# Masking the q scores on two thirds of their columns, moving a cast to ScalarE, and more filler products ahead of the first expert

**Profile.** The page is one execution under the profiler, slowest core; times in us unless marked ns, Lnnn a source line. Parts: engine busy times, 40 slices in busy tenths (PEclk is TensorE's granted clock), DMA queues, the critical chain, the costliest instruction groups (busy, mean ns, idle before and its releaser), DMA issues. The chain is left out here.

```text
span 747.8 us, 22799 instructions
## 1 busy us (share of the span) xinstructions
PE 676.6 (90%) x9058; PEld 580.7 (78%) x9058; DVE 534.6 (71%) x1464; ACT 413.4 (55%) x864; POOL 349.4 (47%) x365
## 2 busy tenths in 40 slices
PE   7789889899999898999987888799999999999995
PEld 6557668677777686777775765499999999999994
DVE  6767658988889889888785556457776577775662
ACT  3326657666667676666674561255664565654550
POOL 5303104446344354454443341235677666776656
PEclk8858999999999999999999789889999999999998
DMA  7934995856165263571543433475666666676411
GB/s 203 248 89 125 270 213 164 238 168 181 60 178 142 88 184 95 165 196 49 151 142 113 142 127 120 137 258 167 206 208 227 209 216 219 193 242 196 132 48 45
DMA packets 99051, 122.57 MB, mean 164 GB/s; under 512 B 8973, under 2 KB 87912, under 8 KB 98962
## 3 DMA queue, kind: packets, MB, share of 16 engines
q1 hardware_dynamic: 79186, 92.88, 42.2%
q0 software_dynamic: 6656, 17.89, 6.4%
q10 hardware_dynamic: 13120, 10.55, 5.5%
HBM read 64.31 MB, written 28.45 MB: 124 GB/s over the span
## 5 line engine op out<-in xcount | busy, mean ns | idle before, releaser
L868 ACT ACTIVATE p_t<-bank 128x512 f32<-128x512 f32 x128 | 76.2, 596 | 78.3 <-PE bank L674 78.1
L1682 DVE SCALAR_TENSOR_TENSOR h_l<-bank,h_h 128x320 fp32r<-128x320 f32 x128 | 62.3, 487 | 74.1 <-ACT h_h L1643 69.6
L1255 POOL TENSOR_TENSOR parts<-rest,parts 128x512 bf16<-128x512 f32 x32 | 37.3, 1164 | 98.1 <-DVE parts L930 98.1
L1564 PE MATMUL bank<-h_h,w_h 128*128 128x320 f32 x256 | 80.5, 314 | 1.9 <-DVE h_l L1682 0.7
L1564 PE MATMUL bank<-xt_h,w_h 128*128 128x320 f32 x256 | 80.6, 315 | 1.4 <-DVE xt_l L1677 1.4
L1564 PE MATMUL bank<-xt_h,w_l 128*128 128x320 f32 x256 | 80.3, 314 | 0.0
L1564 PE MATMUL bank<-xt_l,w_h 128*128 128x320 f32 x256 | 80.2, 313 | 0.0
L1564 PE MATMUL bank<-h_l,w_h 128*128 128x320 f32 x256 | 79.1, 309 | 0.0
L1564 PE MATMUL bank<-h_h,w_l 128*128 128x320 f32 x256 | 79.1, 309 | 0.0
L1076 DVE TENSOR_REDUCE nmx<-bank 128x4 f32<-128x384 f32 x128 | 66.4, 548 | 13.9 <-PE bank L641 13.4
L832 ACT ACTIVATE bank<-mask_k 128x512 f32<-128x512 bf16 x126 | 75.6, 600 | 0.7
(11 more groups left out here) (260 smaller groups left out, 1915.0 us busy)
## 6 DMA issues: line engine op xcount, KB each, us to landing
q_stack_or_weights<-in_L_ffn_w SPq DMA_DIRECT2D x32, 1024.0 KB, 7.4
q_stack_or_weights<-parts SPq DMA_DIRECT2D x96, 128.0 KB
expert_in<-zero ACTq DMA_DIRECT2D x20, 515.0 KB
k_stack_or_last_rows<-parts SPq DMA_DIRECT2D x48, 128.0 KB, 2.4
k_stack<-parts SPq DMA_DIRECT2D x48, 128.0 KB, 2.4
residual<-expert_in SPq DMA_DIRECT2D x16, 259.0 KB
xin<-in_L_attn_x SPq DMA_DIRECT2D x8, 512.0 KB, 6.1
xg<-expert_in SPq DMA_DIRECT2D x16, 256.0 KB
```

Of the source, the lines that this page charges most:

```text
L868: nc.scalar.activation(p_t[slot % NPT][:, :], S2[slot % 2][:, :], ACT.Exp).then_inc(exp_ready.sem, 1)
L1255: g.tensor_tensor(parts[m][:, 2, :], rest[m % 2][:, :], parts[m][:, 1, :], ALU.subtract).then_inc(p3_ready.sem, 1)
L1564: last = mm(dst, l, r, start=(n == 0), stop=(n == len(terms) - 1))
L1682: v.scalar_tensor_tensor(h_l[:, m, :], UP[m % NU][:, 0:CAP], 0.0, h_h[:, m, :].bitcast(F32), ALU.max, ALU.subtract).then_inc(h_split.sem, 1)
```

**Timings so far.**

| what | value |
|---|---|
| median of 3 runs | 745.99 us |
| the profiled execution's own time, its span | 749.56 us, 747.8 us |
| TensorE busy (share of the span) | 676.6 us (90%) |
| VectorE, ScalarE, GpSimd busy | 534.6, 413.4, 349.4 us |
| a stretch of 45 us in the middle steps (220 to 265 us): TensorE, VectorE, ScalarE, GpSimd busy | 41.20, 38.67, 30.39, 20.21 us |
| TensorE's waits for the row maxima, 70 to 430 us | 13.8 us in 18 waits, the longest 1.6 us |
| granted TensorE clock, share of full speed: 220 to 265, 480 to 482, 484 to 490, 498 to 506 us | 1.00, 1.00, 0.50, 1.00 |

**Task.**

```python
mod = (_silu(c) @ wmod).reshape(8, 6, 1, -1)
h = _layernorm(x) * (1 + ca) + sa                    # x is 8 x 512 x 256
sc = einsum('bhnid,bhnjd->bhnij', Qb, Kw) / sqrt(D)  # 64 queries see 128 keys
sc = where(mask, sc, -inf)                           # (j > i) & (j <= i + W), block 0 sees no keys before it
local = einsum('bhnij,bhnjd->bhnid', softmax(sc), Vw)
GK, GV = pool_to_latents(h @ wgk), pool_to_latents(h @ wgv)   # means of 8 tokens
x = x + ga * (gl * local + gr * remote) @ w_out
h = _layernorm(x) * (1 + cb) + sb
expert_idx = argmax(softmax(h @ gate_w.T)); location = cumsum(one_hot) - 1   # kept where < 320
x = x + gb * prob * (relu(h @ w1[e]) @ w2[e])        # by expert, scattered back
```

**Change tried.** The four masks of a head are added after its 16 score blocks instead of ahead of them, and only on the outer two of the three 32-column thirds of each block; the middle third is masked for the first block alone, by one product more. The second bf16 part of each of the four projections is cast by ScalarE, at the end of slots 2 and 3, and no longer by VectorE. The pooled tokens `hbar` are kept once, and the product that needs them twice is made in two halves. Two small VectorE updates of the row numbers become one. Ahead of expert 0, 13 instead of 8 products that nothing reads are issued, and 5 more behind the transposes of its rows.

```diff
                         r = s1_bank(b, h)
-                        for a in range(P // QB):
-                            mm(r[QB * a:QB * a + QB, 0:NT * SEEN], ident_b[:, QB * a:QB * a + QB], mask_q[:, :, :], start=True, stop=False,
-                               skip_group_check=True)
                         for w in range(S // QB):
                             t, a = divmod(w, P // QB)
-                            last = mm(r[QB * a:QB * a + QB, t * SEEN:(t + 1) * SEEN], q_st[p][0:KS_ROWS, h, w * QB:(w + 1) * QB],
-                                      k_st[p][0:KS_ROWS, h * S + w * QB:h * S + w * QB + SEEN], start=False, stop=(w == S // QB - 1),
-                                      skip_group_check=True)
+                            mm(r[QB * a:QB * a + QB, t * SEEN:(t + 1) * SEEN], q_st[p][0:KS_ROWS, h, w * QB:(w + 1) * QB],
+                               k_st[p][0:KS_ROWS, h * S + w * QB:h * S + w * QB + SEEN], start=(t == 0), stop=False,
+                               skip_group_check=True)
...
+                        mm(r[0:QB, QB:2 * QB], ident_b[:, 0:QB], mask_q[:, 0, QB:2 * QB], start=False, stop=False, skip_group_check=True)
+                        for a in range(P // QB):
+                            last = mm(thirds(r[QB * a:QB * a + QB, 0:NT * SEEN])[:, :, 0:3:2, :], ident_b[:, QB * a:QB * a + QB],
+                                      thirds(mask_q[:, :, :].rearrange("p t j -> p (t j)"))[:, :, 0:3:2, :], start=False,
+                                      stop=(a == P // QB - 1), skip_group_check=True)
                         last.then_inc(s1_full.sem, 1)
...
+                    def second_part(b, m):
+                        act.wait_ge(rest_ready.sem, rest_ready.at(b, m + 1))
+                        nc.scalar.activation(parts[m][:, 1, :], rest[m % 2][:, :], ACT.Copy).then_inc(p2_ready.sem, 1)
+
                     def tail(kind, s, c, slot):
+                        for m, name in enumerate(("A.Q0", "A.K0", "A.Q1", "A.K1")):
+                            if name in SLOT_JOBS[slot] and (s, name) in JOB_AT:
+                                second_part(s + 1, m)
...
-                        dve.wait_ge(rest_ready.sem, rest_ready.at(b, m + 1))
-                        v.tensor_copy(parts[m][:, 1, :], rest[m % 2][:, :]).then_inc(p2_ready.sem, 1)
...
                         for k in range(KD):
-                            chained(v.tensor_reduce(hbar[:, k, 0, :], hT[:, k, :].rearrange("p (n c) -> p n c", c=CH), AX_X, ALU.add),
-                                    hbar_chain, b, k + 1)
-                            v.tensor_copy(hbar[:, k, 1, :], hbar[:, k, 0, :]).then_inc(hbar_ready.sem, 1)
+                            v.tensor_reduce(hbar[:, k, :], hT[:, k, :].rearrange("p (n c) -> p n c", c=CH), AX_X, ALU.add
+                                            ).then_inc(hbar_ready.sem, 1)
...
-                            last = mm(r[:, 0:LD], hbar[:, k, :, :], wgv_s[:, k, :], start=(k == 0), stop=(k == KD - 1))
+                            for i in range(2):
+                                last = mm(r[i * NL:(i + 1) * NL, 0:LD], hbar[:, k, :], wgv_s[:, k, :], start=(k == 0), stop=(k == KD - 1))
...
-                        v.tensor_scalar(to[:, :, ROW_T], rows[:, :, ROW_T], float(S), None, ALU.add)
-                        v.tensor_scalar(to[:, :, ROW_G], rows[:, :, ROW_G], 4.0, None, ALU.add)
+                        v.tensor_tensor(to[:, :, ROW_T:ROW], rows[:, :, ROW_T:ROW], bc(row_step[:, :].unsqueeze(1), [P, NT, 2]), ALU.add)
...
-                    for _ in range(8):
-                        mm(YA[0][:, 0:P], ident[:, :], ident[:, :], start=True, stop=True)
+                    def keep_busy(n):
+
+                        for _ in range(n):
+                            mm(YA[0][:, 0:P], ident[:, :], ident[:, :], start=True, stop=True)
+
+                    keep_busy(13)
                     transpose_rows(0, 0, 0)
+                    keep_busy(5)
                     expert_steps(pe, run)
```

More of the change, by code:

```diff
@@ L263, in adaln_moe_kernel @@
             hT_h, hT_l = sb("hT_h", [P, KD, S], F32R), sb("hT_l", [P, KD, S], F32R)
-            hbar = sb("hbar", [P, KD, 2, NL])
+            hbar = sb("hbar", [P, KD, NL])
             mod_b = sb("mod_b", [P, 2, KD])
@@ L316, in adaln_moe_kernel @@
             turn = sb("turn", [1, 1])
+            row_step = sb("row_step", [P, 2])
             lg = sb("lg", [P, NT, E])
@@ L366, in adaln_moe_kernel @@
             ones_set = sem("ones_rows_set")
-            blanks, N_BLANKS = sem("buffers_blanked"), 16
+            blanks, N_BLANKS = sem("buffers_blanked"), 18
             c_inn, wq_in, wk_in = sem("cond_in"), sem("wq_in"), sem("wk_in")
@@ L380, in rows_head @@
                 return w_.rearrange("p k (g r h) -> p (k g) r h", g=2, r=HD)
-            hbar_chain = sig("hbar_chain", KD)
             gate_chain, mx_chain = sig("gate_chain", 1), sig("max_chain", 8)
@@ L531, in job_GK @@
                         for k in range(KD):
-                            last = mm(r[:, 0:NL], wgk_s[:, k, :], hbar[:, k, 0, :], start=(k == 0), stop=(k == KD - 1))
+                            last = mm(r[:, 0:NL], wgk_s[:, k, :], hbar[:, k, :], start=(k == 0), stop=(k == KD - 1))
                         last.then_inc(ring_full, 1)
@@ L635, in scores_q, with thirds @@
                         r = s1_bank(b, h)
-                        for a in range(P // QB):
-                            mm(r[QB * a:QB * a + QB, 0:NT * SEEN], ident_b[:, QB * a:QB * a + QB], mask_q[:, :, :], start=True, stop=False,
-                               skip_group_check=True)
                         for w in range(S // QB):
                             t, a = divmod(w, P // QB)
-                            last = mm(r[QB * a:QB * a + QB, t * SEEN:(t + 1) * SEEN], q_st[p][0:KS_ROWS, h, w * QB:(w + 1) * QB],
-                                      k_st[p][0:KS_ROWS, h * S + w * QB:h * S + w * QB + SEEN], start=False, stop=(w == S // QB - 1),
-                                      skip_group_check=True)
+                            mm(r[QB * a:QB * a + QB, t * SEEN:(t + 1) * SEEN], q_st[p][0:KS_ROWS, h, w * QB:(w + 1) * QB],
+                               k_st[p][0:KS_ROWS, h * S + w * QB:h * S + w * QB + SEEN], start=(t == 0), stop=False,
+                               skip_group_check=True)
+                        def thirds(ap):
+                            return ap.rearrange("p (t c j) -> p t c j", t=NT, c=SEEN // QB)
+                        mm(r[0:QB, QB:2 * QB], ident_b[:, 0:QB], mask_q[:, 0, QB:2 * QB], start=False, stop=False, skip_group_check=True)
[3 more added lines that the diff above has]
+                                      stop=(a == P // QB - 1), skip_group_check=True)
                         last.then_inc(s1_full.sem, 1)
@@ L1337, in prelude @@
                         g.memset(rows[:, :, ROW_G], -1.0).then_inc(blanks, 1)
+                        g.memset(row_step[:, 0:1], float(S)).then_inc(blanks, 1)
+                        g.memset(row_step[:, 1:2], 4.0).then_inc(blanks, 1)
                         g.memset(oh_after[:, 0:NT - 1, :], 0.0).then_inc(blanks, 1)
```

**Effect.** Run time went up by 0.62%.

The changed kernel takes 750.52 us (median of 9 runs, 747.23 to 755.12) against 745.99 us before (median of 9, 743.5 to 748.89): a ratio of 1.0062, with a 95% interval of 1.0034 to 1.0090. The profiled execution of after took 749.70 us. That of before had taken 749.56 us, 3.57 us above its own median, so the two spans are equal at 747.8 us although the medians are not. The traces therefore serve to compare stretch with stretch, and the sums come from the medians.

A forecast was written before the change was run, and what follows sets the result against it. The prediction took TensorE's own sequence, with its waits for VectorE's row maxima, as the bound. Masks 4 us, VectorE 1 us and fillers 2 us, together about 7 us, gave 739 us, 8 times in 10 between 733 and 744.5 us.

The forecast's parts named there:

- A fifth product costs its columns, about 0.01 us a head: In the q scores, the extra block of 32 columns adds about 0.01 us, leaving 0.05 us saved a head.
- seven middle steps: Attention steps where TensorE has little idle time; 112 heads at 0.05 us saved each make 5.6 us.
- Most of the saving would reach the end (4 of 5.6 us): In the q scores, shorter masks save 5.6 us; as some heads wait for maxima anyway, 4 us is counted.
- VectorE's relief is worth 1 us: VectorE loses four casts of about 0.43 us a batch and small work, mostly in slack; 1 us is counted.
- The casts on ScalarE just fit: In slot 2 the next exponential ends some 1.4 us later, about 264.95 us, before its reader at 265.12 us.
- The forecast of the other side: Exponential misses its reader, TensorE stalls about 1.5 us in seven steps: 752 us; slower by over 0.5% had chance 0.07.
- More filler products give 2 us at expert 0: Ahead of expert 0, added products fill most of 1.45 us idle; a clock staying up gives 2.5 us, 2 counted.

**Why the prediction was wrong.**

**The main cause of the slowdown.** TensorE's program is longer by one product a head, and in the first attention step TensorE then runs out of instructions while the DMA engines are full: it stands for 3.83 us inside a run of products that has no wait, at a DMA share of 1.12 just before, and goes on at half the clock, so that the next eight products take 3.78 us instead of 1.99. The first step took 55.28 us instead of 50.68. One product of 32 columns more a head, put alone into the kernel before, makes that stand (4.57 us) and takes the time from 746.73 to 749.92 us; the new masks alone take it to 750.9. With the masks undone and all else as changed the kernel takes 747.61. With the changed program left as it is and the blocks of zeros moved out of the first step, the stand vanishes and that step takes 50.52 us.

That the missing thing is the instructions is nowhere written in the trace; two counts in it bear it out. First, the stop comes at a number of products and not at a job. Counted from the start of the span, it comes behind product 1224 in the three kernels that have the stand. That is the 46th product of the run in the changed kernel and the 54th in the two others, which have eight products fewer ahead of the run (those of the pooled values). With four mask products a head it comes behind product 1223, which is there the last of the eight behind the run. Secondly, the instructions come in packets of 16 KB on a DMA queue (q8), and TensorE went on 2.5 to 3.3 us after the ninth packet had begun. The table counts both from the beginning of the seventh packet, read from the DMA view and the timeline.

| kernel | stop, us | TensorE at its last product ahead of the stop, us after the 7th packet | 9th packet, us after the 7th |
|---|---|---|---|
| changed | 3.83 | 11.46 | 12.81 |
| before, with the new masks alone | 4.11 | 11.25 | 12.58 |
| before, with one product of 32 columns more a head | 4.57 | 11.35 | 13.59 |
| changed, with the old masks | 1.76 | 13.32 | 12.41 |
| changed, with four mask products | 2.65 | 12.84 | 12.61 |
| changed, zeros in the second step | none | 11.69 (product 1224) | 9.62 |
| changed, zeros earlier in the first step | none | 12.65 (product 1224) | 10.36 |

With the zeros in the second step TensorE needs as long to product 1224 as in the changed kernel (11.69 against 11.46 us), but the packet comes 3.2 us sooner, and nothing stops. In the kernel before the packet comes after 11.34 us, and the stop of 1.18 us there is one for ScalarE. That these packets are TensorE's is concluded from the two counts.

The Trainium skill, "Runtime: NRT & Kernel Launch", section "Instruction fetch mechanics", says that an engine's instructions stream in by 16 KiB blocks over a DMA queue of its own, and that the cost of crossing a block is "mostly hidden". The trace agrees on the way (67 packets and 1.10 MB in queue q8 here, 65 and 1.06 MB before), and on the hiding in the middle steps, where no stop without a releaser is longer than 0.52 us; in the first step, with the DMA engines full, it was not hidden.

Point by point:

- *A fifth product costs its columns, about 0.01 us a head.* This is the step that failed. The prediction took TensorE's own sequence as the price of the masks, 0.05 us saved a head, on 112 heads in "seven middle steps". The program has six; the seventh of that sum is the first step, and there the masks cost 3.2 to 4.2 us (one product more alone, the new masks alone) instead of saving 0.8.
- *Most of the saving would reach the end (4 of 5.6 us).* The saving itself was sized nearly right, 0.04 us a head where two heads follow each other (0.30 for 0.34 us), but less than half of it reached the end: a middle step became some 0.18 us shorter, not about 0.6. With the old masks and all else as changed such a step took 49.70 us, so that of the way from 49.79 to 49.61 us the masks have about half. Over three middle steps TensorE's busy time fell by 1.35 us and their length by 0.60 (before and then after: the stretch and its length, the busy time of TensorE, its weight loads, VectorE, ScalarE and GpSimd with their instructions, the granted clock, the share of the DMA engines and GB/s):

```profile
209.04:358.51 149.47, 138.01 (x2691) 110.29 (x2688) 128.05 (x379) 99.59 (x203) 67.87 (x66) 1.00 0.47 138
```

```profile
211.88:360.75 148.87, 136.66 (x2751) 109.50 (x2748) 120.23 (x358) 105.89 (x214) 67.63 (x66) 1.00 0.47 138
```

The rest became waiting. TensorE's five largest waits in these steps grew from 11.3 to 12.0 us together, of which the wait for the row maxima has 0.2 (5.9 to 6.1). In sum over the span that wait grew by 0.4 us; by the view of waits, before and after (us, times, longest):

```profile
PE bank L637 <- DVE nmx L1076: 14.8, 20, 1.6
```

```profile
PE bank L639 <- DVE nmx L1086: 15.2, 22, 1.3
```

- *VectorE's relief is worth 1 us.* VectorE became 21.0 us less busy (534.6 to 513.6), most of it where nothing waited for it: in the three middle steps above it lost 7.8 us of work, and they became 0.60 us shorter. The merged row update moved the awaited maximum forward by 0.06 to 0.07 us in a middle step (it began 0.21 us behind the reciprocal ahead of it before, and 0.14 or 0.15 us after), which is at most 0.5 us over the steps.
- *The casts on ScalarE just fit.* This held: the delayed exponential ended at 267.55 us and its reader began at 267.78, a margin of 0.23 us where 0.17 was forecast. The forecast of the other side built on this exponential missing its reader; slower came true by another way.
- *More filler products give 2 us at expert 0.* The added products do fill the idle time (0.34 us left of 1.45), and where the clock was low behind the old fillers the gain has the size forecast. But the clock there was not low each time. The first 21 products of expert 0 took 5.76 us in the trace of before, 4.72 us in that of the kernel with one product more, and 3.40 us with the new masks alone, at granted clocks of 0.50, 0.59 and 1.00 over the first 4 us; all three have the 8 old fillers and the idle time of 1.45 us. In the five traces with the new fillers they took 3.39 or 3.40 us at 1.00. So the fillers gave 0 to 2.4 us an execution; what they give in the median is not shown.

What stays open: the changed kernel without the added masks is still 0.21% above before (1.0002 to 1.0039), and with four mask products 0.34% (1.0008 to 1.006). In their traces, one of each, the first step takes 51.90 and 50.40 us, against 50.68 before, so that the longer stop (1.76 and 2.65 us for 1.18) can be the reason in the first kernel at most. The longer stops would fit a program still longer by 26 other calls (two more for each batch's pooled values, ten more fillers), though most of these come late; that was not tried alone.

**What to carry to other kernels.**

An instruction has a price beyond its columns: in a long unrolled program look for the places where an engine stands with no releaser, and at the DMA share there, before adding even a tiny product to every head. To tell such a stand from a wait, count the engine's instructions: a stand that keeps its number when the program ahead of it changes does not belong to the job in which it shows. A saving in front of a wait is worth what that wait lets through; add up a stage's saving only over the stretches in which the engine does not wait next. And a low clock in one profiled execution is not yet a loss of the kernel: only several traces of the same stretch show how often it comes.

**What the runs showed of the hardware.**

- TensorE can stand for 3.8 to 4.6 us inside a run of products without any wait in the program, where the DMA engines were busy at a share of about 1.1; with the same program and a share of 0.00 to 0.04 it did not.
- The place is a count of products: 1223 or 1224 in all five kernels that stopped without a releaser there. With five mask products a head it lies inside the run, with four behind the next eight products. The time at which TensorE resumed stayed within 99.47 to 101.99 us in all six kernels that left the zeros where they were.
- After the stand of 3.83 us eight products of 256 columns took 3.78 us, at a granted clock of 0.50 from 100 to 104 us, against 2.00 us at 1.00 where there was no stand. After the stops of 1.76 and 2.65 us the clock stayed at 1.00 in those 4 us.
- Behind the same idle time of 1.45 us the first 21 products of expert 0 took 5.76, 4.72 and 3.40 us in three traces.

The Trainium skill, "DMA: Bandwidth & Descriptors", section "Queues, rings and completion order", says that each DMA engine serves its queues in turn, a packet at a time. That would let data packets delay a packet of instructions; the runs show the delay (12.81 us for two packets with the zeros, 9.62 without), not the order within an engine.
